# A fused mixer and routed expert layer: tile table, dummy rows, expert splits and two small placements

## What was changed

The loop over routed tiles starts after eight unrolled tiles (`FRONT`) in place of four. Experts 6 and 7 are split one piece behind a tile (two behind tile 1), and their loads are issued between the tiles. The tile table is made behind gate 3 of the last group's shared layer; experts 3 to 5 are split around it in another order. Dummy rows, written by two transfers for each expert, are copied by one from rows in DRAM. The low parts of step 7 move from GpSimd to VectorE, the inverse root of group 1's second half stands one step later on GpSimd, and two small VectorE orders change.

```diff
--- before.py
+++ after.py
@@ -43,6 +43,7 @@
 ROW_W = 2 * L + 16
 SLOT = slice(L, L + 2)
 RING = 4
+FRONT = 2 * RING
 EPS = 1e-5
 ROUTE_SCALE = 2.5
 WS = 256.0
@@ -50,7 +51,7 @@
 CONST_W = 4 * P + 20 + SLOTS + Q + 1
 KREV = L + P
 SPLITS = 3
-DVE_LOWS = (0, 1, 3, 5, 6, 8, 9, 11) + tuple(range(2 * HG - 2, H, 2))
+DVE_LOWS = (0, 1, 3, 5, 6, 7, 8, 9, 11) + tuple(range(2 * HG - 2, H, 2))
 DOWN_AT = SM
 WARM = 20
 
@@ -412,7 +413,7 @@
 
         half = EX_PARTS // 2
         first_half, second_half = tuple(range(half)), tuple(range(half, EX_PARTS))
-        between = [(e, c) for e in (3, 4, 5) for c in range(EX_PARTS)][:2 * (SM - 1)]
+        pieces_behind = {1: [(6, 0), (6, 1)], 2: [(6, 2)], 3: [(6, 3)]} | {c + 4: [(7, c)] for c in range(EX_PARTS)}
 
         block = stack.enter_context(nc.Block())
 
@@ -559,14 +560,13 @@
             sp.wait_ge(base_stored, 32 * (G - 1))
             sp.wait_ge(rows_sent, 16 * 2 * Q * (G - 1))
             load_expert(4)
+            sp.wait_ge(init_done, 48)
             sp.wait_ge(pair_ready, G)
             for e in range(E):
                 r = sp.value_load(pad_row[0:1, e:e + 1], min_val=0, max_val=TROWS - P)
-                sp.dma_start(pair_rows[bass.ds(r, P), 0:2 * L], kept[G - 1][:, 0, 0:2 * L]).then_inc(pads_sent, 16)
-                sp.dma_start(pair_words[bass.ds(r, P), SLOT], table0[0:P, :]).then_inc(pads_sent, 16)
+                sp.dma_start(pair_words[bass.ds(r, P), 0:L + 2], pair_words[E * EROWS:TROWS, 0:L + 2]).then_inc(pads_sent, 16)
                 if e in (3, 5):
                     load_expert(5, e - 3, e - 2)
-            load_expert(6)
 
             def row_of(t):
 
@@ -580,12 +580,13 @@
                 sp.dma_start(ids[slot][:], pair_words[bass.ds(row_of(t), P), SLOT]).then_inc(ids_in[slot], 16)
 
             sp.wait_ge(tiles_ready, 1)
-            sp.wait_ge(pads_sent, 16 * 2 * E)
+            sp.wait_ge(pads_sent, 16 * E)
             sp.wait_ge(rows_sent, 16 * 2 * Q * G)
             load_tile(0, 0)
             load_tile(1, 1)
             load_tile(2, 2)
             load_tile(3, 3)
+            load_expert(6, 0, 1)
 
             def turn_hidden(t, slot):
                 if not isinstance(t, int) or t >= 2:
@@ -598,18 +599,23 @@
                 sp.dma_start(by_hidden[slot].rearrange("p (a t) -> p a t", t=P), by_token[slot], transpose=True
                              ).then_inc(hidden_in[slot], 16)
 
-            for t in range(RING):
+            for t in range(FRONT):
                 sp.wait_ge(r_gu, t + 1)
-                load_tile(t + RING, t)
+                load_tile(t + RING, t % RING)
                 turn_hidden(t, t % 2)
                 if t == 0:
                     for u in range(RING):
                         load_ids(u, u)
                     sp.wait_ge(base_ready, Q * G)
                     store(out_rows[G - 1], x_tok[(G - 1) % 3], base_stored)
-                elif t < 3:
-                    load_expert(E - 1, *(first_half, second_half)[t - 1])
-            with sp.Fori(1, TILES // RING - 1) as j:
+                elif t >= RING:
+                    sp.wait_ge(added[t % 2], 16 * (t // 2 - 1))
+                    load_ids(t, t % RING)
+                if t < 2:
+                    load_expert(6, t + 2)
+                elif t < 2 + EX_PARTS:
+                    load_expert(E - 1, t - 2)
+            with sp.Fori(FRONT // RING, TILES // RING - 1) as j:
                 for u in range(RING):
                     t = RING * j + u
                     sp.wait_ge(r_gu, t + 1)
@@ -741,7 +747,7 @@
                         inverse_root(1)
                     elif g > 0 and h == 1:
                         inverse_root(2 * g)
-                    elif 0 < g < G - 1 and h == 4:
+                    elif 0 < g < G - 1 and h == (5 if g == 1 else 4):
                         inverse_root(2 * g + 1)
                     for i in pieces_at.get((g, h), ()):
                         piece(i)
@@ -1069,18 +1075,18 @@
             tile_gate_up(0, 0, 1, first_weights)
             down(G - 1, 3, first=SM // 2)
             following = weights_of(1), need_of(1)
-            for t in range(1, RING + 1):
+            for t in range(1, FRONT + 1):
                 w, need = following
                 pe.wait_ge(piece_l, need)
                 tile_gate_up(t, t % RING, t // RING + 1, w)
-                if t < RING:
+                if t < FRONT:
                     following = weights_of(t + 1), need_of(t + 1)
                 if t == 2:
                     pe.wait_ge(base_ready, Q * (G - 1) + 1)
                 if t >= 2:
                     tile_down(t - 2, t % 2, t // 2, weights_of(t - 2))
             pe.wait_ge(piece_l, (E - 1) * EX_PARTS)
-            with pe.Fori(1, (TILES - 3) // RING) as j:
+            with pe.Fori(FRONT // RING, (TILES - 3) // RING) as j:
                 for u in range(1, RING + 1):
                     t = RING * j + u
                     tile_gate_up(t, u % RING, j + u // RING + 1, weights_of(t))
@@ -1315,20 +1321,12 @@
             expert_for_pool(pool_expert, 3)
             for m in range(1, SM):
                 gated_silu(G - 1, m, gates[m % 2])
-                if m == 1:
-                    expert(*between[2 * m - 2])
-                    expert(*between[2 * m - 1])
-                    gated_high(G - 1, m)
-                elif m < SM - 1:
-                    expert(*between[2 * m - 2])
-                    gated_high(G - 1, m)
-                    expert(*between[2 * m - 1])
-                else:
-                    gated_high(G - 1, m)
-                    expert(*between[2 * m - 2])
-                    expert(*between[2 * m - 1])
-            expert(5, 2, 3)
-            expert(6)
+                if m < SM - 1:
+                    expert(3 + (m - 1) // 2, 2 * (m - 1) % EX_PARTS)
+                gated_high(G - 1, m)
+                if m < SM - 1:
+                    expert(3 + (m - 1) // 2, 2 * (m - 1) % EX_PARTS + 1)
+            expert(5)
 
             def tile_silu(t, slot):
                 act.wait_ge(r_gate, t + 1)
@@ -1355,14 +1353,14 @@
             tile_silu(0, 0)
             tile_high(0, 0, 0)
             act.wait_ge(down_ready, Q * G)
-            for t in range(1, RING + 1):
+            for t in range(1, FRONT + 1):
                 tile_silu(t, t % 2)
                 tile_high(t, t % 2, t // 2)
                 if t >= 2:
                     tile_out(t - 2, (t - 2) % RING, (t - 2) // RING + 1)
-                if t >= 3:
-                    expert(E - 1, *(first_half, second_half)[t - 3])
-            with act.Fori(1, (TILES - 3) // RING) as j:
+                for e, c in pieces_behind.get(t, ()):
+                    expert(e, c)
+            with act.Fori(FRONT // RING, (TILES - 3) // RING) as j:
                 for u in range(1, RING + 1):
                     t = RING * j + u
                     tile_silu(t, u % 2)
@@ -1757,9 +1755,9 @@
                         pairs(g - 1)
                     finish(s0 + h, h, g)
                     if g == 1 and h == 4:
+                        values(2)
                         skip_term(1, 2)
                         skip_term(1, 3)
-                        values(2)
                     if g == G - 1 and h == HG - 1:
                         expert(0, 0)
                     if g < G - 1 and h >= HG - 2:
@@ -1778,9 +1776,9 @@
             mixed_tile(G - 1, 2)
             mixed_tile(G - 1, 3)
             mixed_moments(G - 1, True)
+            gated(G - 2, SM - 1)
+            mixed_shift(G - 1)
             expert(0, 2)
-            mixed_shift(G - 1)
-            gated(G - 2, SM - 1)
             feed_low(G - 1, range(0, 2))
             add_shared(G - 2, 0)
             feed_low(G - 1, range(2, 3))
@@ -1797,18 +1795,18 @@
             pairs(G - 1)
             for m in range(1, SM):
                 gated_product(G - 1, m, ups[m % 2])
-                if m < SM - 1:
-                    expert(*between[2 * m - 2])
-                    gated_low(G - 1, m)
-                else:
-                    gated_low(G - 1, m)
-                    expert(*between[2 * m - 2])
-                expert(*between[2 * m - 1])
-            expert(5, 2, 3)
-            tile_table()
+                if m < 3:
+                    expert(3, 2 * m - 2)
+                gated_low(G - 1, m)
+                if m < 3:
+                    expert(3, 2 * m - 1)
+                elif m == 3:
+                    tile_table()
+            expert(4, *first_half)
             add_shared(G - 1, 0)
+            expert(4, *second_half)
             add_shared(G - 1, 1)
-            expert(6)
+            expert(5)
 
             def tile_gated(t, slot):
                 if not isinstance(t, int) or t > 0:
@@ -1838,12 +1836,12 @@
             tile_low(0, 0)
             add_shared(G - 1, 2)
             add_shared(G - 1, 3)
-            for t in range(1, RING + 1):
+            for t in range(1, FRONT + 1):
                 tile_gated(t, t % 2)
```

(6 more changed lines are left out.)

## What the kernel has to compute

```python
x = x + mixer(_layernorm(x), k, skip, ctx)      # 32 steps of 8 heads: outer products, causal convolution, sum
xf = _layernorm(x).reshape(T, D)                # T = 2048 tokens, D = 512
scores = sigmoid(xf @ gate_w.T)
topk_w, topk_idx = top_k(scores, 2)             # of 8 experts
topk_w = topk_w / (topk_w.sum(-1, keepdims=True) + 1e-20) * 2.5
shared = silu(xf @ shared_wg.T) * (xf @ shared_wu.T) @ shared_wd.T          # width 704
h = silu(xf @ exp_wg[e].T) * (xf @ exp_wu[e].T)                             # width 352, each expert e
out = x + shared + sum of the two picked experts (h @ exp_wd[e].T) * topk_w
```

## The kernel as it stood

| what | value |
|---|---|
| median of three runs | 740.62 us |
| the profiled execution, its span | 739.87 us, 738.1 us |
| TensorE matmuls busy | 662.6 us, 90% |
| VectorE, ScalarE, GpSimd busy | 441.9, 295.0, 359.7 us |
| mean granted clock of TensorE | 0.958 |

### One profiled run, no edit

How to read it: one execution, slowest core, us unless ns; L and a number is a source line. 1 busy time by engine, 2 the same in 40 slices (tenths; PEclk the granted TensorE clock), 3 DMA queues, 4 the chain that set the end, 5 groups by cost and what they waited for, 6 DMA issues and landing times.

```text
span 738.1 us, 11620 instructions
## 1 busy us (share of the span) xinstructions
PE 662.6 (90%) x3475; PEld 332.6 (45%) x3476; DVE 441.9 (60%) x719; ACT 295.0 (40%) x374; POOL 359.7 (49%) x298
## 2 busy tenths in 40 slices
PE   5979588967999999999999899888599999999993
PEld 3534143433444444444444344334255555555561
DVE  5999488766987686987886779762312212212210
ACT  5456368424234543235430487521322322322321
POOL 3999999466677257666652135200222232232232
PEclk8999799999899999999999999979799999999998
DMA  7935136021326601307114659947968888888864
GB/s 211 273 104 138 58 85 142 16 71 27 108 96 118 156 14 26 134 15 128 30 58 164 272 112 355 322 105 161 178 97 128 128 132 131 129 135 129 132 85 57
DMA packets 131668, 91.53 MB, mean 124 GB/s; under 512 B 98144, under 2 KB 111968, under 8 KB 131104
## 3 DMA queue, kind: packets, MB, share of 16 engines
q1 hardware_dynamic: 122880, 71.49, 39.8%
q0 software_dynamic: 8176, 18.75, 14.4%
q10 hardware_dynamic: 576, 0.82, 0.5%
HBM read 44.22 MB, written 25.65 MB: 95 GB/s over the span
## 4 chain that ended last, share of the span: by engine, by line
PE 50%; DVE 18%; DMA 9%; POOL 7%; issue 5%; ACT 5%; SPq 3%; POOLq 0%; DVEq 0%; ACTq 0%
PE banks L803 14%; PE banks L804 14%; PE banks L805 14%; DMA out<-xf,ids 5%; POOL arena L649 4%; PE banks L895 2%; DVE arena L1457 2%; DVE mixT L1464 2%; DVE stats L1470 2%; DVE arena L1654 2%; PE banks L900 2%; PE banks L899 2%; DMA mixT<-x_tok 1%; POOL arena L677 1%; DMA arena<-split_filters 1%
## 5 line engine op out<-in xcount | busy, mean ns | idle before, releaser
L649 POOL TENSOR_TENSOR arena<-arena 128x512 f32<-128x512 f32 x120 | 138.5, 1186 | 52.3 <-DVE arena L1443 26.1
L766 POOL DMA_INDIRECT out<-xf,ids x39 | 62.3, 1597 | 202.4 <-DMA out<-xf,ids 145.1
L803 PE MATMUL banks<-arena 128*128 128x512 f16 (+1 forms) x330 | 125.4, 380 | 23.9 <-ACT arena L1102 8.8
L804 PE MATMUL banks<-arena 128*128 128x512 f16 (+1 forms) x330 | 125.1, 379 | 0.0
L805 PE MATMUL banks<-arena 128*128 128x512 f16 (+1 forms) x330 | 124.9, 379 | 0.0
L803 PE MATMUL banks<-arena,normed 128*128 x312 | 98.7, 316 | 5.5 <-issue 5.5
L1819 DVE SCALAR_TENSOR_TENSOR hm<-banks,silu 128x256 f32<-128x256 f32 x39 | 16.5, 424 | 141.7 <-PE banks L805 141.7
L804 PE MATMUL banks<-arena,normed 128*128 x312 | 98.6, 316 | 0.0
L805 PE MATMUL banks<-arena,normed 128*128 x312 | 98.6, 316 | 0.0
L1457 DVE TENSOR_TENSOR arena<-banks,arena 128x512 f32<-128x512 f32 x128 | 80.8, 680 | 20.7 <-PE banks L805 20.5
L1109 ACT ACTIVATE arena<-arena 128x2048 f16<-128x2048 f32 x31 | 59.1, 1905 | 76.6 <-POOL arena L649 73.9
(11 more groups left out here) (193 smaller groups left out, 1083.7 us busy)
## 6 DMA issues: line engine op xcount, KB each, us to landing
arena<-split_filters SPq DMA_DIRECT2D x31, 256.0 KB, 3.4
arena<-in_expert_w SPq DMA_DIRECT2D x12, 544.0 KB, 8.4
stages<-in_expert_w SPq DMA_DIRECT2D x10, 544.0 KB, 5.2
arena<-in_ctx_hidden SPq DMA_DIRECT2D x4, 1024.0 KB, 7.9
arena<-in_ctx SPq DMA_DIRECT2D x8, 512.0 KB, 6.4
out<-x_tok SPq DMA_DIRECT2D x6, 512.0 KB, 5.4
x_tok<-in_expert_w SPq DMA_DIRECT2D x5, 544.0 KB, 6.4
mixT<-in_expert_w SPq DMA_DIRECT2D x5, 544.0 KB, 7.1
```

The lines of the kernel that those rows point to most:

```text
L649: nc.gpsimd.tensor_tensor(kv[s % 2][:, lb * COLS:(lb + 1) * COLS].rearrange("p (b j i) -> p b j i", i=NH, j=NH), v[:, a, None, :].to_broad ...
L766: nc.gpsimd.indirect_dma_start(out=out, out_offset=bass.IndirectOffsetOnAxis(ap=ids[slot][:, 0:1], axis=0), in_=yg[slot], in_offset=None, ...
L803: nc.tensor.matmul(dst, wh, xh, start=(k == 0), stop=False)
L804: nc.tensor.matmul(dst, wh, xl, start=False, stop=False)
```

## Forecast, written ahead of the run

TensorE was taken as full over the middle of the run, with gains only where it stands still: 6.5 + 7.3 + 2.5 + 8 is 24 us, less 4 us leaves 20 us, so 720 us, range 711 to 730.

## Timing with the edit

Change in run time: -3.4%.

The changed kernel takes 714.99 us, the median of four executions (712.45 to 717.2), against 740.46 us before (a fourth execution joins the three named ahead): a ratio of 0.966, with a 95% interval of 0.9614 to 0.9706. It is faster by 25.5 us. The prediction was 720 us with 711 to 730. The profiled execution took 712.94 us and has a span of 710.9 us, so its stages add up to a little more than the difference of the medians.

What follows compares the result with a forecast made beforehand.

Steps and rivals of the forecast that it cites:

- Step 7 on VectorE: TensorE's 8.8 us wait at about 80 us, really for GpSimd's low parts delaying the next outer product: 6.5 us gained.
- The table ahead of the down product that waits for it: Last group's shared layer: making the tile table before the down product removes TensorE's 7.3 us wait.
- half pace behind the wait: Products after TensorE's wait for the tile table ran at half pace; 2.5 us counted as gain.
- Time for the pieces of expert 7 to land: Ahead of the routed-tile loop: the 5.5 us wait goes; 8 us counted of 11.9 us lost at 520 to 540 us.
- 4 us taken off for splits and loads between the eight unrolled tiles: Front tiles: eight pieces split between them lengthen each tile's chain and their loads meet row transposes; 4 us lost.
- The way in which it could have ended slower: Sync engine stands at piece loads, front-tile rows late: 3 us for each of eight tiles, about 745 us; slower chance 0.04.
- The dummy rows and the inverse root, counted as nothing: Dummy-row transfers and group 1's inverse root on GpSimd: no gain or loss counted.

## Afterwards

### Why the prediction was right on the side and the range, and where it missed

The forecast was 720 us, faster. The kernel measured 714.99 us against 740.46 us, so the gain of 25.5 us was larger than the 20 us forecast. The main cause is that TensorE no longer stands still around the first routed tiles. From the last group's ranks to tile 0 it needs 40.7 us in place of 50.2, and from tile 0 to the end 236.1 us in place of 244.3: 17.7 us of the 27.2 us between the two profiles. With experts 6 and 7 loaded and split as early as before, and four unrolled tiles in place of eight, the kernel took 733.11 us, 18.1 us more, and these two stretches took 50.0 and 243.4 us again.

- **Step 7 on VectorE, counted at 6.5 us.** The size was right, and a little small; the reason was right in the engine and wrong in the path. TensorE came to the end of the mixer's first group at 95.8 us in place of 103.0, 7.2 us earlier. With step 7 alone back on GpSimd it came there at 105.0 us, the kernel took 722.85 us, 7.9 us more, and TensorE's 8.8 us wait at about 80 us returned. The engine named at that wait was ScalarE, and I was right to look to GpSimd; but it was not the next outer product, held up behind 6.6 us of low parts, that TensorE lacked. It lacked the low parts themselves, which step 7's convolution multiplies: it went on 0.1 us after the first of the four was done. GpSimd came to them only after the outer product of step 8 and a piece of weights, at 81.7 us; VectorE made them at 73.8 us. That the count of 6.5 us, worked out from the wrong path, came near the 7.2 us measured is luck.
- **The table ahead of the down product that waits for it, 7.3 us, with 2.5 us of half pace behind the wait.** The size was right: the stretch from the last ranks to tile 0 became 9.5 us shorter. The reason was only half of it. I credited the 7.3 us to the table's place and gave the later loads and splits of expert 6 no term of their own. But with the table early and expert 6 loaded and split ahead of the tiles as before, TensorE waited 7.3 us at the same place for tile 0's rows, and the stretch was 50.0 us, as if the table had not moved. The sync engine stood for 13.9 us at a load of expert 6 whose staging was not free, with the row loads behind it. Moving only two loads of expert 6 in front of the row loads cost 8.3 us, with the sync engine standing at them for 13.8 us and TensorE waiting 4.1 us for rows. The Trainium skill, "DMA: Bandwidth & Descriptors", section "Anatomy of one DMA — SWDGE (gpsimd) path", says of the DMA engines in general that they do not wait on semaphores: the wait takes place on the issuing sequencer before dispatch. The 13.8 us on the sync engine's own queue agree. So the early table and the late loads are both needed for one gain. Of the 9.5 us, the early table without the late loads kept 0.2 us (50.0 against 50.2), and the late loads with the table and the pieces of experts 3 to 5 as before kept 3.0 us (47.2 us). Undone singly the two cost 8.0 and 18.1 us over the whole run, and what they share must not be counted twice.
- **Time for the pieces of expert 7 to land, counted at 8 us.** Right in kind, and a little small. The 5.5 us wait ahead of the loop is gone, and for the same 1290 matmuls from tile 0 to the end TensorE was busy for 3.9 us less, so 9.4 us in all. With four unrolled tiles and early splits the wait was back. The 3.9 us are the clock's, whose mean in this stretch rose from 0.96 to 0.98: before, from 531.2 to 533 us, right behind that wait, it was 0.50, the lower of its two levels (1.2 and 2.4 GHz), and it was 0.74 over 520 to 540 us; after, it was 1.00 there.
- **4 us taken off for splits and loads between the eight unrolled tiles.** Too much, and a part of why the forecast was too cautious. The net of the two was put at 4 us, and from tile 0 to the end the time fell by 8.2 us. From 500 to 520 us TensorE was busy for 20.00 of 20 us with the splits running between the tiles. What the waits there lost was about 1.2 us: 5.5 in place of 5.0 us for turned hidden rows, and 0.6 us of a new short wait. No run took the splits alone out from between the tiles.
- **The way in which it could have ended slower:** the sync engine standing at piece loads, with the rows late. In the changed kernel, with the row loads ahead of them, it stood at piece loads for 0.5 us in all from 440 to 530 us. It is the same mechanism that cost 8.3 us with two loads of expert 6 in front.
- **The order of VectorE's work at the end of the mixer** was not in the sum at all. Ahead of the change a split of an expert piece stood before the last gated product, and TensorE's down product waited 2.7 us for it. With that order alone put back the wait returned, and the stretch from the mixed rows to the ranks was 33.7 us in place of 30.8. That is 2.9 us that I left out.
- **The dummy rows and the inverse root, counted as nothing.** Not contradicted: with both and the shift of the values put back the kernel took 716.8 us, not clear of 714.99, and the group in which root and shift stand took 115.2 us after the change and 114.9 before. The inverse root did let GpSimd work earlier, but its idle time moved on: 13.18 us ahead of the root and 10.24 us ahead of the next outer product became 3.35 and 16.76 us.

By stages, the forecast had 6.5, 0, 9.8 and 4 us, 20.3 in all, and the profiles show 6.6, 2.9, 9.5 and 8.2 us, 27.2 in all. So nearly all of what it was short lies in two places: 4.2 us behind the start of tile 0 and the 2.9 us that were left out. By the medians it was short by 5.5 us.

### What to carry to other kernels

Where one engine issues transfers in order, ask of each load whether it can stand waiting for a buffer, and put the loads that the critical engine needs next ahead of it; an earlier result behind a blocked queue gains nothing. When two changes each take away one of two waits that end at the same place, either alone shows little (here 0.2 and 3.0 us of 9.5), and the waits must not be added. At every wait ask not only which engine is named but what that engine had ahead in its own order: here a GpSimd subtraction hid behind the name of a ScalarE filter, and a weight split behind a gated product.

### What the runs showed of the hardware that was not expected

One step's outer products on GpSimd, four instructions, took 4.14 us with no low part on VectorE beside them and 6.21 us with one. GpSimd and then VectorE, in the changed kernel:

```profile
76.00 4.14 POOL L655 TENSOR_TENSOR arena<-arena 128x512 f32<-128x512 f32 x4 [2.77 <-ACT arena L1155]
...
82.19 6.21 POOL L655 TENSOR_TENSOR arena<-arena 128x512 f32<-128x512 f32 x4
```

```profile
76.01 2.48 DVE L1455 TENSOR_TENSOR arena<-banks,arena 128x512 f32<-128x512 f32 x4
...
82.12 2.29 DVE L1441 TENSOR_TENSOR arena<-arena 128x2048 f16<-128x2048 f32 x1 [1.31 <-ACT arena L1115]
```

The longer one began beside a VectorE subtraction of 2.29 us and took 2.07 us more, nearly all of that subtraction's length. The shorter one ran beside 2.48 us of VectorE products, which read one of their two inputs from PSUM (`banks`), and was no longer for it. The Trainium skill, "SBUF — State Buffer", section "Who interferes with whom", says that a VectorE instruction with two inputs from SBUF contends with a GpSimd instruction that reads SBUF; these rows agree. In the kernel before, the same subtraction, that of step 8, began at 81.67 us beside GpSimd's low parts of step 7, and the first of those four took 3.24 us where the other three took 1.15 us. So the move did not bring this delay; it changed what the delay falls on. The subtraction that was moved, step 7's, ran at 73.81 us, while GpSimd stood idle for 2.77 us, and cost it nothing.
